# The last head pair in an order of its own, with a second output bank, and its first steps inside the pair ahead

## What was changed

In the pair ahead of the last, TensorE also does the last pair's second step of logits, the selection of its compressed keys and values (`select`), its first transposes and its third step of logits; the other engines follow with the scores, exponentials, row factors and evacuations that belong to them. Two of VectorE's additions into `acc` move from there into the last pair. The last pair has its own order on TensorE, ScalarE and VectorE: its half 1 builds up in the bank `p_conv` and not in `p_o`, `pv(2)` opens that bank, and both `comp_out` and all four `y` stand behind `pv(3)`. Of its evacuations of step 2, both halves go to ScalarE. On GpSimd the scaling of blocks 2 and 3 moves ahead of the split of the output weights.

```diff
+                    scale(2)
+                    scale(3)
                 pool.wait_ge(outw_in[s], (i + 1) * 16)
                 pool.wait_ge(filled[1], pr.p * (RING_PER_PAIR // 2) + RING0 // 2)
                 pool.tensor_copy(out=ow_h[:], in_=out_w[s][:]).then_inc(ow_split, 1)
                 pool.wait_ge(ow_split, pr.p * 2 + 1)
                 pool.tensor_tensor(out=ow_l[:], in0=out_w[s][:], in1=ow_h[:], op=ALU.subtract).then_inc(ow_split, 1)
-                scale(2)
-                scale(3)
+                if pr.p < NP - 1:
+                    scale(2)
+                    scale(3)
                 scale(4)
                 scale(5)
                 if split:
...
+                ahead = p == NP - 2
+                o_bank = [p_o, p_o if prep else p_conv]
...
                 def pv(step):
-                    if step % 2 == 0:
+                    to = o_bank[step // 2]
+                    if step == 2 and not prep:
+                        pe.wait_ge(csim_read, p + 1)
+                    elif step % 2 == 0:
                         pe.wait_ge(o_evac, p * 2 + (step // 2 + FREE_BANK))
                     pe.wait_ge(pt_evac, p * T + (2 * step + 2 + FREE_BANK))
                     for b in (2 * step, 2 * step + 1):
                         for c in range(0 if b else 1, 2):
                             for h in range(2):
-                                last = pe.matmul(p_o[64 * h:64 * h + 64, (b % 4) * P:(b % 4 + 1) * P].rearrange("p (s n) -> p s n", s=2),
+                                last = pe.matmul(to[64 * h:64 * h + 64, (b % 4) * P:(b % 4 + 1) * P].rearrange("p (s n) -> p s n", s=2),
                                                  v_tok[s][:, b - 1 + c, 64 * h:64 * h + 64], prob_T[step % 2][:, :, c, b % 2, h],
-                                                 start=(b == 0), stop=True, skip_group_check=True)
+                                                 start=(b == 0 or (b == 4 and c == 0 and not prep)), stop=True, skip_group_check=True)
                         last.then_inc(pv_done, 1)
...
-                    else:
+                    elif prep:
                         pe.wait_ge(o_evac, p * 2 + (1 + FREE_BANK))
-                    pe.matmul(p_o[:].rearrange("p (b s n) -> p b s n", b=4, s=2), cv_bd[:],
+                    pe.matmul(o_bank[half][:].rearrange("p (b s n) -> p b s n", b=4, s=2), cv_bd[:],
                               pc_T[:].rearrange("p (s b n) -> p b s n", s=2, b=T)[:, 4 * half:4 * half + 4],
-                              start=(half == 1), stop=(half == 0), skip_group_check=True).then_inc(comp_done, 1)
+                              start=(half == 1 and prep), stop=(half == 0 or not prep), skip_group_check=True).then_inc(comp_done, 1)
...
+                def select(p):
+                    pe.wait_ge(conv_evac, p + 1)
+
+                    for h in range(2):
+                        pe.matmul(ck_ps[64 * h:64 * h + 64, 16 * h:16 * h + 16], conv_s[:], sel[:, 16 * h:16 * h + 16],
+                                  start=True, stop=True, skip_group_check=True)
+                    pe.matmul(cv_ps, sel_v[:].rearrange("p a b -> p (a b)"), conv_s[:], start=True, stop=True,
+                              skip_group_check=True).then_inc(sel_done, 1)
+
+                if not prep:
+                    turn_probs(1)
+                    sims(p, s, 3)
+                    pv(0)
+                    pe.wait_ge(ckcv, p + 1)
+                    for g in range(4):
+                        last = pe.matmul(cst_ps[32 * g:32 * g + 32], ck_bd[:], q_T[s][:, g * 256:(g + 1) * 256],
+                                         start=True, stop=True, skip_group_check=True)
+                    last.then_inc(csT_done, 1)
+                    pv(1)
+                    pe.wait_ge(csT_evac, p + 1)
+                    for j in range(2):
+                        last = pe.transpose(p_conv[:, 256 + j * P:256 + (j + 1) * P], cs_T[:, j * P:(j + 1) * P], ident[:])
+                    last.then_inc(csim_done, 1)
+                    turn_probs(2)
+                    pv(2)
+                    turn_probs(3)
+                    comp_turn()
+                    pv(3)
+                    comp_out(0)
+                    comp_out(1)
+                    for j in range(4):
+                        y(j)
+                    return
...
                 turn_probs(1)
                 sims(p, s, 3)
                 pv(0)
                 pv(1)
                 comp_turn()
                 turn_probs(2)
-                if prep:
-                    sims(p + 1, nx, 0)
+                sims(p + 1, nx, 0)
                 comp_out(0)
-                if prep:
-                    conv(nx, pr.nxt_use, 16, 40)
+                conv(nx, pr.nxt_use, 16, 40)
                 turn_probs(3)
                 comp_out(1)
+                if ahead:
+                    sims(p + 1, nx, 1)
                 y(0)
                 y(1)
+                if ahead:
+                    conv(nx, pr.nxt_use, 40, CBS).then_inc(conv_done, 1)
                 pv(2)
                 pv(3)
-                if prep:
+                if ahead:
+                    select(p + 1)
+                    turn_probs(0, p + 1)
+                    sims(p + 1, nx, 2)
+                else:
                     conv(nx, pr.nxt_use, 40, CBS).then_inc(conv_done, 1)
                 y(2)
...
+                def turned(step, p=p):
                     act.wait_ge(pt_done, p * T + (2 * step + 2 + FREE_PT))
                     act.wait_ge(pv_done, p * T + (2 * step - 2 + FREE_PV))
                     lo = 0 if step else 128
-                    for sub in range(1 if step > 1 else 2):
+                    for sub in range(1 if step == 3 or (step == 2 and prep) else 2):
                         act.copy(turned_pt[step % 2][:, sub, lo:], p_pt[sub][:, lo:]).then_inc(pt_evac, 1)
...
+                if not prep:
+                    exps(p, 4)
+                    exps(p, 5)
+                    turned(1)
+                    act.wait_ge(csT_done, p + 1)
+                    act.copy(cs_T[:], cst_ps).then_inc(csT_evac, 1)
+                    exps(p, 6)
+                    exps(p, 7)
+                    act.wait_ge(cs_ready, p + 1)
+                    act.activation(c_e[:], c_s[:], ACT.Exp).then_inc(ce_ready, 1)
+                    turned(2)
+                    turned(3)
+                    evac("c0")
+                    o_high(0)
+                    o_high(1)
+                    return
...
                 turned(3)
-                if prep:
-                    exps(p + 1, 1)
+                exps(p + 1, 1)
+                if p == NP - 2:
+                    exps(p + 1, 2)
+                    exps(p + 1, 3)
                 o_high(1)
+                if p == NP - 2:
+                    turned(0, p + 1)
...
+                o_bank = [p_o, p_o if prep else p_conv]
...
+                if not prep:
+                    scores(p, 4)
+                    scores(p, 5)
+                    dve.wait_ge(sel_done, p + 1)
+                    for h in range(2):
...
+                    scores(p, 6)
+                    scores(p, 7)
+                    row_scale(4, 2)
+                    y_add(2, Pair(i, 0), PAIR_ITEMS)
+                    dve.wait_ge(csim_done, p + 1)
+                    dve.tensor_tensor(out=c_s[:], in0=csim_ps, in1=mask_c[:].unsqueeze(2).broadcast_to([P, T, 2, NB]), op=ALU.add).then_inc(csim_read, 1)
+                    dve.wait_ge(csim_read, p + 1)
+                    cs2 = c_s[:].rearrange("p b h n -> p (b h) n")
+                    link_c(dve.tensor_reduce(c_m[:], cs2, AX.X, ALU.max))
+                    dve.tensor_tensor(out=cs2, in0=cs2, in1=c_m[:].unsqueeze(2).broadcast_to([P, 2 * T, NB]), op=ALU.subtract).then_inc(cs_ready, 1)
+                    row_scale(6, 2)
+                    y_add(3, Pair(i, 0), PAIR_ITEMS)
+                    dve.wait_ge(ce_ready, p + 1)
+                    ce2 = c_e[:].rearrange("p b h n -> p (b h) n")
...
+                    turned_back(3)
+                    evac("c1")
+                    o_low(0)
+                    o_low(1)
+                    for j in range(4):
+                        y_add(j)
+                    return
...
-                if prep:
-                    scores(p + 1, 0)
+                scores(p + 1, 0)
                 o_low(0)
-                if prep:
-                    scores(p + 1, 1)
+                scores(p + 1, 1)
                 turned_back(3)
+                if p == NP - 2:
+                    scores(p + 1, 2)
+                    scores(p + 1, 3)
+                    row_scale(0, 2, p + 1)
                 y_add(0)
                 y_add(1)
-                o_low(1)
-                if prep:
+                if p == NP - 2:
                     conv_out(p + 1, pr.nxt, pr.nxt_use)
-                y_add(2)
-                y_add(3)
-                assert c[0] == CCHAIN and l[0] == LCHAIN, (c, l)
+                    row_scale(2, 2, p + 1)
```

(128 more changed lines are left out.)

## The computation

```python
xn = _layernorm(x)
# attention, on rms_norm(xn)
q, k, v = split(x @ w_qkv)                      # 32 heads, 64 wide
ck = einsum('bhnti,hoit->bhno', k blocks + k_pos, kc_w) + kc_b
cv = einsum('bhnti,hoit->bhno', v blocks + v_pos, vc_w) + vc_b
# ck, cv: 4 memory rows ahead, then 16 block rows
comp  = softmax(where(cmask, -max, q ck^T * SCALE)) cv
local = softmax(masked q [k_prev, k]^T * SCALE) [v_prev, v]   # blocks of 128
out = ((cw0 + cw1) * local + cw2 * comp) @ w_out              # cw: sigmoid gates
# feed-forward: gelu(xn @ ternary(w1) + b1) @ ternary(w2) + b2
return x + out + ffn
```

## Where the time went without the edit

| | us |
|---|---|
| time, median of 3 runs (527.82 to 530.9) | 530.49 |
| time of the profiled execution | 525.82 |
| its span in the profile | 524.1 |
| PE busy | 505.6 (96%) |
| DVE busy | 404.7 (77%) |
| ACT busy | 303.9 (58%) |
| POOL busy | 196.9 (38%) |

### Its profile

How to read it: one execution, slowest core, us unless ns; L and a number is a source line. 1 busy time by engine, 2 the same in 40 slices (tenths; PEclk the granted TensorE clock), 3 DMA queues, 4 the chain that set the end, 5 groups by cost and what they waited for, 6 DMA issues and landing times.

```text
span 524.1 us, 21696 instructions
## 1 busy us (share of the span) xinstructions
PE 505.6 (96%) x9130; PEld 409.0 (78%) x9130; DVE 404.7 (77%) x1253; ACT 303.9 (58%) x865; POOL 196.9 (38%) x272
## 2 busy tenths in 40 slices
PE   6998999999999999999999999999999999999975
PEld 6886787878787878788787878787878878787754
DVE  6599768696969688787868696968787786869674
ACT  3877538284755647382828374664748282828461
POOL 4858313333343415152333233342515243333141
PEclk9999999999999999999999999999999999999989
DMA  8820835270808072534526180908162443600002
GB/s 287 367 93 4 323 130 223 67 301 14 353 4 355 12 277 89 222 146 157 209 92 276 32 335 4 355 12 318 49 251 116 186 181 116 251 13 3 3 2 81
DMA packets 18289, 82.68 MB, mean 158 GB/s; under 512 B 3728, under 2 KB 7056, under 8 KB 9744
## 3 DMA queue, kind: packets, MB, share of 16 engines
q1 hardware_dynamic: 18192, 81.29, 39.5%
HBM read 80.24 MB, written 1.05 MB: 155 GB/s over the span
## 4 chain that ended last, share of the span: by engine, by line
PE 87%; DVE 7%; issue 2%; ACT 1%; POOL 1%; DMA 1%; POOLq 0%; SPq 0%; DVEq 0%; ACTq 0%
PE bank L463 26%; PE bank L483 11%; PE bank L618 10%; PE bank L652 9%; PE bank L504 9%; PE bank L608 7%; PE bank L584 3%; PE bank L641 3%; PE bank L472 2%; PE bank L673 2%; PE bank L630 2%; PE bank L556 1%; DVE g_l L1082 1%; PE bank L679 1%; PE bank L664 1%
## 5 line engine op out<-in xcount | busy, mean ns | idle before, releaser
L412 POOL TENSOR_TENSOR prob_pad<-prob_pad,rloc 128x384 f32<-128x384 f32 (+1 forms) x128 | 99.7, 800 | 288.8 <-DVE rloc L1137 288.8
L842 ACT ACTIVATE prob_pad<-s_neg,ncol 128x192 f32<-128x192 f32 (+1 forms) x256 | 112.1, 440 | 14.1 <-DVE ncol L1068 12.6
L1009 DVE TENSOR_TENSOR kvb<-bank,pos_T 64x512 f32<-64x512 f32 x120 | 82.4, 687 | 2.8
L1068 DVE CUSTOM_DVE_ANT_0 s_neg<-bank,mask_l 128x192 f32<-128x192 f32 (+1 forms) x256 | 75.5, 346 | 7.5 <-PE bank L504 5.0
L463 PE MATMUL bank<-xr_h,pw_h 128*128 128x512 f32 x192 | 79.8, 415 | 0.4 <-POOL pw_l L329 0.4
L463 PE MATMUL bank<-xr_l,pw_h 128*128 128x512 f32 x192 | 75.3, 392 | 0.0
L463 PE MATMUL bank<-xr_h,pw_l 128*128 128x512 f32 x192 | 74.9, 390 | 0.0
L483 PEld LDWEIGHTS bank<-conv_w,kvb 128*32 128x32 f32 x4096 | 59.5, 110 | 12.9 <-issue 12.9
L483 PE MATMUL bank<-conv_w,kvb 128*32 128x64 f32 x4096 | 67.5, 220 | 0.0
L1143 DVE TENSOR_TENSOR acc<-acc,bank 128x512 f32<-128x512 f32 x64 | 44.0, 688 | 19.8 <-PE bank L652 18.9
L858 ACT COPY turned_pt<-bank 128x512 f32<-128x512 f32 (+1 forms) x96 | 49.7, 553 | 13.3 <-PE bank L608 13.3
(11 more groups left out here) (166 smaller groups left out, 963.6 us busy)
## 6 DMA issues: line engine op xcount, KB each, us to landing
conv_w<-in_conv_dram SPq DMA_DIRECT2D x64, 1024.0 KB, 9.0
proj_w<-in_proj_dram SPq DMA_DIRECT2D x16, 384.0 KB, 3.6
raw<-in_w_dram SPq DMA_DIRECT2D x2, 1024.0 KB, 7.7
out_w<-in_L_attn_w_out_dram SPq DMA_DIRECT2D x16, 128.0 KB, 2.1
acc<-in_x_dram SPq DMA_DIRECT2D x4, 256.0 KB, 3.9
out_dram<-acc SPq DMA_DIRECT2D x4, 256.0 KB, 2.2
pos_T<-in_pos_dram SPq DMA_DIRECT2D x1, 960.0 KB, 20.9
conv_b<-in_bias_dram SPq DMA_DIRECT2D x16, 16.0 KB, 12.2
```

What stands on the lines that cost most here:

```text
L412: pool.tensor_tensor(out=prob[:, b % 4, :, lo:KW], in0=prob[:, b % 4, :, lo:KW], in1=rloc[:, b].unsqueeze(2).broadcast_to([P, 2, KW - lo]) ...
L842: act.activation(prob[:, b % 4, h, lo:KW], s_neg[:, b % 2, h, lo:KW], ACT.Exp, bias=ncol[:, b, h:h + 1], scale=-1.0, accum_out=lsum[:, b, ...
L1009: dve.tensor_tensor(out=kvb[r, :, c:c + NB // 2], in0=ps[r, :].rearrange("p (n t) -> p t n", t=CBS), in1=pos, op=ALU.add).then_inc(bd2_rea ...
L1068: ins = dve.tensor_tensor_reduce(out=s_neg[:, b % 2, h, lo:KW], in0=p_sim[h][:, (b % 2) * 256 + lo:(b % 2) * 256 + KW], in1=mask_l[:, 1 if ...
```

## Measured

New time over old: 0.9886, so faster.

The changed kernel takes 522.76 us (median of 4, 522.18 to 523.66) against 530.69 us for the kernel before on the same chip (median of 4, 527.82 to 532.4): a ratio of 0.9886, 95% interval 0.9843 to 0.9929. The profiled executions differ by much less. Their times are 525.82 and 522.82 us, their spans 524.1 and 521.0 us, so 3.1 us in the profile against 7.9 us in the medians. Both numbers have to be explained.

A forecast was written before the change was run, and what follows sets the result against it. TensorE was taken never to rest up to the last pair, so gains come only from filling that pair's holes. Waits 3.8 us plus clock 1.3 us make 5.1 us: 530.5 - 5.1 = 525.4 us, 8 times in 10 between 521.5 and 528.5.

The forecast's parts named there:

- Waits, from 7.6 to 3.8 us: Last pair: TensorE's 7.6 us of waits on chains through other engines fall to about 3.8 us, a gain of 3.8 us.
- The replay of the new order: Last pair, replayed from profile durations: 2.0 us of waits before the third value product, 3.8 us in all.
- Moved work costs its full length in the pair ahead: Pair ahead of the last: TensorE never rests there, so about 2.5 us of moved matmuls cost the same.
- 1.3 us back from the clock: Last pair's matmuls: a granted clock of 0.68 costs about 1.6 us; fewer waits ahead give 1.3 us back.
- The way to no gain: Last pair: a hole after the denser start halves the clock for 6 to 7 us of matmuls, adding about 5 us.

## Review

### Why the prediction was right, and where a step missed

The forecast was 525.4 us, 5.1 us less than 530.5 us, in a range of 521.5 to 528.5 us. Measured were 522.76 us against 530.69 us, and in a second measurement 523.67 us against 529.49 us. The direction and the range held. One term, what the clock gives back, failed in the two profiles; over many executions a gain of about its size is there.

**The main cause** is that TensorE waits less in the last pair: 3.3 us in place of 7.6 us, with the same work (23.56 against 23.62 us busy). The last transposes of the last pair come 4.68 us sooner: 19.61 us behind the last matmul that both orders share, in place of 24.29 us. What stands behind them got 0.33 us longer, so 4.35 us are left, and a line fitted through the spans of 90 executions of the kernel before, the changed one and five variants, against the time that each spent at half clock, gives the same 4.35 us (+- 0.5) between the two at an equal time at half clock. It takes both parts of the change. The head start alone, with one output bank, is worth 1.6 us: TensorE then stands for 3.27 us on the compressed softmax with transposed probabilities that it may not use. The second bank alone is worth nothing. In the old order it is 0.1 us longer, and the last scaling on GpSimd holds the last transposes back. In the new order without head start it is 0.1 us shorter, and there the compressed logits come late: ScalarE stands 2.43 us for them, and the third value product then 2.28 us for ScalarE's copies.

**Waits, from 7.6 to 3.8 us.** Nearly right, and a little too careful. The replay of the new order left 3.8 us of waits; the trace has 3.3 us (26.89 us to the last matmul less 23.56 us busy). Of these the replay had 2.0 us ahead of the third value product, and the trace has as much: 1.33 us on ScalarE's copies, and 0.45 and 0.23 us on GpSimd's scaling around the transposes before. It had the first output split, which takes 1.17 us. It also had a wait before the last value product, and there the trace has none; that is where the 0.5 us went.

**Moved work costs its full length in the pair ahead.** Right: the busy time of TensorE over the stretch is 23.62 us before and 23.56 us after. Selection, two steps of logits and the first transposes are in the pair ahead, and no matmul waits between the shared one and the compressed logits of the last pair (11.86 us, all of them busy).

**1.3 us back from the clock.** This is the step that missed. It put the cost of the half clock in the last pair at 1.6 us, and held that fewer waits in front would give 1.3 us of that back. In the first two profiles it gave back nothing: 3.4 us at half clock before (from 504.8 us) and 3.4 us after (from 507.9 us), on the third value product and the transposes instead of the last logits and the first two value products. In a second profile of the changed kernel the same waits had no half clock behind them, and the stretch from the shared matmul to the end was 29.16 us in place of 30.21 us. So the 3.4 us cost 1.05 us and not 1.6 us, and whether they come differs from execution to execution. The clock does give something back over many executions, but only part of it can be placed. The kernel before had a median of 12.7 us at half clock (mean granted clock 0.988 over 38 executions), the changed one 7.3 us (0.993 over 8). At the fitted 0.31 us for each, that is 1.7 us. That the holes of the last pair have to do with it was shown by filling them in the kernel before with 19 matmuls of the identity that nothing reads: the median of the mean clocks rose to 0.994 and the time fell from 529.06 to 527.46 us, with no order changed; in its profile the last pair was at full clock, and the stretch from the shared matmul to the end took 33.38 us in place of 34.56 us. How much of the 1.7 us lies in the last pair of the changed kernel is not shown, because the prologue, with the same code, was at half clock for none, 3.4 or 6.8 us in the profiles. So 4.35 us of waits and some 1.7 us of clock make 6.1 us, which answers to the 5.8 us of the second measurement. The 7.9 us of the first, with four executions on each side and 4.6 us between the fastest and the slowest of the kernel before, are not explained beyond that.

**The way to no gain**, half clock for the rest of the kernel and 531 us, did not come: after 3.4 us the clock was full again. It was not empty, though. With the head start and one output bank the profile of that variant has 10.25 us at half clock from within the hole of 3.27 us on, and the median was 528.81 us, within 0.2% of the kernel before. (By the forecast's own terms that way leads to 530.5 - 3.8 + 5 = 531.7 us.)

The profiled execution of the kernel before was at a mean clock of 0.997, where the median execution is at 0.988. That goes with profiles that differ by only 3.1 us (4.35 us in the last stretch, less 1.25 us by which the changed kernel was behind ahead of it, with 3.4 us at half clock in the prologue, in code that is the same).

The Trainium skill, page "TensorE: Matmul & The Clock Gate", section "HAM oscillation — how this bites in real kernels", describes a kernel whose matmul engine waits between bursts and starts each burst at half clock, and prices that at the throttled time times (1 - 1.2/2.4). The runs here agree that waits bring half clock (the median of the mean clocks rose from 0.988 to 0.994 once the holes of the last pair were filled), though not behind every burst of waits, and they do not agree with the price: an estimate by the page's formula is 0.5 us for each us at half clock, the executions show 0.31 us, and the measurement decides. The two profiles of the changed kernel show where the rest went: the groups of matmuls took less than twice as long at half clock (16 records of transposes 1.12 against 0.72 us), and a wait of 0.22 us for the compressed softmax disappeared behind them.

### What to carry to other kernels

- The end of a software pipeline has several chains through other engines. Bringing one forward (here the softmax) was worth 1.6 us, freeing one buffer (here the output bank) nothing, and both together 4.35 us. Ask of each, before it is built, which chain ends last once it is in place, and price the pair before dropping a half.
- Hold a profile's mean granted clock against those of the other executions before subtracting spans. Here the one profile of the kernel before stood 5 us below its median.
- A wait of TensorE may cost more than its length, in the matmuls behind it. But put down no fixed refund for removing some of the waits: between two profiles here it was zero, with a third it was 1.05 us, and over many executions an estimate from the fit is 1.7 us.

### What the runs showed of the hardware

- The granted clock of one and the same program differs from execution to execution: 0.981 to 0.997 over 38 executions of the kernel before, with spans from 523.8 to 530.1 us. In the profiles of eight kernels and repeats the prologue, whose code is the same, was at half clock for none, 3.4 or 6.8 us. In slices of 0.5 us the clock is at 1.00 or at 0.50 but for the slices in which it changes, which are its two levels, 2.4 and 1.2 GHz.
- Behind the same hole of 1.33 us it fell to half in one execution of the changed kernel and stayed full in another; the value product behind the hole took 1.74 and 1.09 us. The Trainium skill, page "TensorE: Matmul & The Clock Gate", section "Part 1: The HAM clock gate (the "warmup" mystery)", says of a kernel's start that the same kernel has more or fewer slow matmuls from run to run; these traces show the same in the middle and at the end of a kernel.
- The holes of TensorE in the last pair ahead of the half clock were 1.39, 0.54 and 1.94 us in the kernel before and 0.45, 0.23 and 1.33 us in the changed one, with TensorE busy in between.
- A 128x128 fp32 matmul of the identity with its weight load took 0.25 us where eight followed each other at full clock (1.98 us for eight). The trace has two records for each (16 for the eight), so a length per record is half of what a filler takes.
